# Segment sums with bf16 one-hot matrices and values in three bf16 parts, and an earlier source index in the segment maximum

## What was changed

In the sums the one-hots, their transposes and the identity become bf16; the transposition becomes a product with the identity. The table of the tiles and the values of each chunk are split into three bf16 parts whose sum is the f32 value, the products are taken with all three parts side by side (24 columns for 8, 60 for 20), and VectorE adds the three parts of each result out of PSUM. In the largest values the word is split into source and destination ahead of the wait for the transposes, and the mask is made at the old place; one semaphore counts the spreads of all slots in place of four.

```diff
                 dve.wait_ge(word_in[s], (i + 1) * 16)
                 nc.vector.tensor_scalar(source[s], word[s], 8, None, ALU.logical_shift_right)
                 nc.vector.tensor_scalar(low[s], word[s], 255, None, ALU.bitwise_and).then_inc(source_ready, 1)
+            def compare_low(i, s):
                 dve.wait_ge(source_ready, i * N + (s + 1))
                 nc.vector.tensor_tensor(other[s], b.iota.unsqueeze(1).broadcast_to([P, EQ, P]),
                                         low[s].unsqueeze(2).broadcast_to([P, EQ, P]),
...
+                    dve.wait_ge(other_ready, i * N + (s + 1))
+                    dve.wait_ge(got_in[s], (i + 1) * (16 * EQ))
+                    take_apart(i + 1, s)
                     dve.wait_ge(turned[s], i + 1)
                     tile = dve.value_load(tiles_i[0:1, bass.ds(i * N + s, 1)], min_val=0, max_val=TILES - 1)
                     nc.vector.tensor_reduce(best[s], psum[:, 4 * (s % 2):4 * (s % 2) + 4, :], AX.X,
                                             ALU.max).then_inc(best_ready[s % 2], 1)
-                    dve.wait_ge(spread_ready[s], i + 1)
-                    dve.wait_ge(got_in[s], (i + 1) * (16 * EQ))
-                    take_apart(i + 1, s)
+                    dve.wait_ge(spread_ready, (i + 1) * N + s)
+                    compare_low(i + 1, s)
...
-    hot = [carve(at + 512 * s, [EQ, P]) for s in R]
-    at += 512 * SUM_SLOTS
-    hot_t = [carve(at + 512 * s, [EQ, P]) for s in R]
-    at += 512 * SUM_SLOTS
+    hot = [carve(at + 256 * s, [EQ, P], BF16) for s in R]
+    at += 256 * SUM_SLOTS
+    hot_t = [carve(at + 256 * s, [EQ, P], BF16) for s in R]
+    at += 256 * SUM_SLOTS
+    parts = [carve(at + 128 * s, [EQ, 3, W], BF16) for s in R]
+    at += 128 * SUM_SLOTS
+    looked = [carve(at + 32 * s, [EQ, 2 * HEADS]) for s in R]
+    at += 32 * SUM_SLOTS
+    whole = [carve(at + 32 * s, [W]) for s in R]
+    at += 32 * SUM_SLOTS
+    ident_bf = carve(at, [P], BF16)
+    info_p = carve(at + P // 2, [TILES, 3, 2 * HEADS], BF16)
+    at += P // 2 + TILES * 3 * HEADS
+    rest = carve(at, [TILES, 2 * HEADS])
...
+    def in_parts(split, v, left, step):
+        if step == 0:
+            return nc.vector.tensor_copy(split(0), v)
+        if step == 1:
+            return nc.vector.tensor_tensor(left, v, split(0), ALU.subtract)
+        if step == 2:
+            return nc.vector.tensor_copy(split(1), left)
+        return nc.vector.tensor_tensor(split(2), left, split(1), ALU.subtract)
...
+            for step in range(4):
+                t.then(in_parts(lambda k: info_p[:, :, k, :], info, rest, step))
+            t.then(nc.vector.tensor_copy(ident_bf, b.ident))
...
-                    t = Tally(dve, z_step, base=(first + s) * 3)
-                    e = psum[:, 4 + s, 0:32].rearrange("p (q f) -> p q f", q=EQ)
+                    t = Tally(dve, z_step, base=(first + s) * 4)
+                    e = looked[s]
+                    t.then(nc.vector.tensor_reduce(
+                        e, psum[:, 4 + s, 0:SUMS_AT].rearrange("p (q k f) -> p q f k", q=EQ, k=3), AX.X, ALU.add))
                     t.then(nc.vector.tensor_tensor(z[s], got[s][:, :, 0:HEADS], e[:, :, 0:HEADS], ALU.add))
                     leaky(dve, t, z[s])
                     t.mark(nc.vector.tensor_tensor(z[s], z[s], e[:, :, HEADS:], ALU.subtract))
                         got[s][:, :, HEADS:HEADS + GAT].rearrange("p q (h e) -> p q h e", h=HEADS),
                         value[s][:, :, 0:HEADS].unsqueeze(3).broadcast_to([P, EQ, HEADS, EXPERTS]),
                         ALU.mult).then_inc(value_ready, 1)
+                for step in range(4):
+                    for s in R:
+                        if step == 0:
+                            dve.wait_ge(value_ready, first + (s + 1))
+                        else:
+                            dve.wait_ge(split_step, first * 4 + (step - 1) * N + (s + 1))
+                        in_parts(lambda k: parts[s][:, :, k, :], value[s], value[s], step).then_inc(split_step, 1)
                 for s in R:
                     dve.wait_ge(summed, first + (s + 1))
-
+                    nc.vector.tensor_reduce(
+                        whole[s], psum[:, 4 + s, SUMS_AT:SUMS_AT + 3 * W].rearrange("p (k f) -> p f k", k=3), AX.X,
+                        ALU.add).then_inc(made_whole, 1)
+                for s in R:
+                    dve.wait_ge(made_whole, first + (s + 1))
                     dve.wait_ge(added, first + (s + 1))
                     tile = dve.value_load(tiles_i[0:1, bass.ds(first + s, 1)], min_val=0, max_val=TILES - 1)
                     a = sums[:, bass.ds(tile, 1), :].rearrange("p o f -> p (o f)")
-                    nc.vector.tensor_tensor(a, a, psum[:, 4 + s, 32:32 + W], ALU.add).then_inc(added, 1)
+                    nc.vector.tensor_tensor(a, a, whole[s], ALU.add).then_inc(added, 1)
...
-                        last = nc.tensor.transpose(psum[:, s, q * P:(q + 1) * P], hot[s][:, q, :], b.ident)
+                        last = nc.tensor.matmul(psum[:, s, q * P:(q + 1) * P], hot[s][:, q, :], ident_bf,
+                                                start=True, stop=True)
                     last.then_inc(turned, 1)
                 for s in R:
                     pe.wait_ge(copied, first + (s + 1))
-                    pe.wait_ge(z_step, first * 3)
+                    pe.wait_ge(z_step, first * 4)
                     pe.wait_ge(added, first + 1)
                     tile = pe.value_load(tiles_i[0:1, bass.ds(first + s, 1)], min_val=0, max_val=TILES - 1)
                     for q in range(EQ):
-                        last = nc.tensor.matmul(psum[:, 4 + s, 8 * q:8 * q + 8], hot_t[s][:, q, :],
-                                                info[:, bass.ds(tile, 1), :].rearrange("p o f -> p (o f)"),
+                        last = nc.tensor.matmul(psum[:, 4 + s, 24 * q:24 * q + 24], hot_t[s][:, q, :],
+                                                info_p[:, bass.ds(tile, 1)].rearrange("p o k f -> p (o k f)"),
                                                 start=True, stop=True)
                     last.then_inc(looked_up, 1)
                 for s in R:
-                    pe.wait_ge(value_ready, first + (s + 1))
+                    pe.wait_ge(split_step, first * 4 + 3 * N + (s + 1))
                     for q in range(EQ):
-                        last = nc.tensor.matmul(psum[:, 4 + s, 32:32 + W], hot[s][:, q, :], value[s][:, q, :],
+                        last = nc.tensor.matmul(psum[:, 4 + s, SUMS_AT:SUMS_AT + 3 * W], hot[s][:, q, :],
+                                                parts[s][:, q].rearrange("p k f -> p (k f)"),
```

More of the change, by code:

```diff
@@ L1954, in segment_max @@
     got_in = of_slots("got_in")
-    spread_ready, turned = of_slots("spread_ready"), of_slots("turned")
+    spread_ready, turned = sem("max_spread_ready"), of_slots("turned")
     best_ready = [sem(f"max_best_ready{n}") for n in range(2)]
@@ L2005, in _ @@
                 take_apart(0, s)
+            for s in R:
+                compare_low(0, s)
             t = Tally(dve, counted_step)
@@ L2031, in _ @@
             rounds = act.value_load(loops_i[0:1, 1:2], min_val=1, max_val=MOST)
+            act.sem_inc(spread_ready, N - 1)
             with act.Fori(0, rounds) as i:
@@ L2041, in _ @@
                                                         bias=got[s][:, q, h:h + 1], scale=MASKED)
-                    last.then_inc(spread_ready[s], 1)
+                    last.then_inc(spread_ready, 1)
         @block.tensor
@@ L2049, in _ @@
                 for s in R:
-                    pe.wait_ge(spread_ready[s], i + 1)
+                    pe.wait_ge(spread_ready, (i + 1) * N + s)
                     pe.wait_ge(best_ready[s % 2], i * (N // 2) + s // 2 if s >= 2 else i * (N // 2))
@@ L2065, in _ @@
                     pool.wait_ge(source_ready, i * N + (s + 1))
-                    pool.wait_ge(spread_ready[s], i)
+                    pool.wait_ge(spread_ready, i * N + s)
                     pool.wait_ge(store_out[s], i * 16)
@@ L2100, in segment_sum @@
     at += 80 * SUM_SLOTS
-    hot = [carve(at + 512 * s, [EQ, P]) for s in R]
-    at += 512 * SUM_SLOTS
-    hot_t = [carve(at + 512 * s, [EQ, P]) for s in R]
-    at += 512 * SUM_SLOTS
+    hot = [carve(at + 256 * s, [EQ, P], BF16) for s in R]
[12 more added lines that the diff above has]
+    rest = carve(at, [TILES, 2 * HEADS])
+    at += TILES * 2 * HEADS
     less = carve(at, [TILES, HEADS])
@@ L2113, in segment_sum @@
         sem_("z_step"), sem_("exp_ready"), sem_("value_ready"), sem_("summed"), sem_("added"))
-    counted_exp = sem_("counted_exp")
+    counted_exp, split_step, made_whole = sem_("counted_exp"), sem_("split_step"), sem_("made_whole")
     sorted_c = b.sorted_d.rearrange("(c p q) o -> c p (q o)", p=P, q=EQ)
@@ L2117, in segment_sum @@
     MOST = (MAX_CHUNKS + N) // N
+    SUMS_AT = EQ * 3 * 2 * HEADS
     def chunk(view, c):
@@ L2202, in _ @@
```

(8 more changed lines are left out.)

## The program it belongs to

```python
h = (x_flat @ W_gat).reshape(M, HEADS, NUM_EXPERTS)      # HEADS = 4, NUM_EXPERTS = 4
a_src = (h * att_src).sum(-1)
a_dst = (h * att_dst).sum(-1)
e = jax.nn.leaky_relu(a_src[src] + a_dst[dst], negative_slope=0.2)
e_max = jax.ops.segment_max(e, dst, num_segments=M)
ee = jnp.exp(e - e_max[dst])
denom = jax.ops.segment_sum(ee, dst, num_segments=M)
alpha = ee / (denom[dst] + 1e-16)
msg = h[src] * alpha[:, :, None]
agg = jax.ops.segment_sum(msg, dst, num_segments=M).reshape(M, HEADS * NUM_EXPERTS) + b_gat
```

## Baseline

| what | us |
|---|---|
| median time of 3 runs | 25,983.9 |
| profiled execution | 25,979.5 |
| its span | 25,977.8 |
| largest values, first gather to end of stage | about 23,595 to 24,608 |
| sums, 47 rounds | about 24,615 to 25,545 |
| sums: VectorE, one equality of 128x512 (L2179) | 0.686 |
| sums: VectorE, one step of 128x16 (L2187, L2189) | 0.171 |
| sums: ScalarE, one copy of 128x512 out of PSUM (L2249) | 0.598 |
| experts: weight load of 68x128 bf16 (L1608) | 0.098 |
| sums: granted TensorE clock, share of full speed | 0.50 |

### One profiled run, no edit

One profiled execution on the slowest core, in us unless ns is written; L12 is line 12 of the kernel. 1 busy time (PEld: TensorE's weight loads), 2 busy tenths in 40 slices (PEclk: granted clock), 3 DMA queues, 4 the chain that ended last, 5 costly groups with the idle time before them and its releaser, 6 DMA issues. The chain is left out here.

```text
span 25977.8 us, 619175 instructions
## 1 busy us (share of the span) xinstructions
PE 23098.4 (89%) x255215; PEld 10544.6 (41%) x255216; DVE 23898.1 (92%) x21685; ACT 20330.4 (78%) x26898; POOL 4007.8 (15%) x1536
## 2 busy tenths in 40 slices
PE   2688999999999999999999999999999999964583
PEld 1453344434434433443344334433433443423583
DVE  8883999999999999999999999999999999996535
ACT  1577888888888888888888888888888888856810
POOL 0002999990000000000000000000000000005600
PEclk6899999999999999999999999999999999986755
DMA  2000000000000000000000000000000000001104
GB/s 90 20 2 18 6 7 8 8 7 7 8 13 7 8 7 7 7 7 7 14 7 8 7 7 7 8 7 14 7 7 7 7 7 8 7 7 18 18 10 159
DMA packets 410197, 383.17 MB, mean 15 GB/s; under 512 B 185732, under 2 KB 367504, under 8 KB 405712
## 3 DMA queue, kind: packets, MB, share of 16 engines
q1 hardware_dynamic: 323362, 295.61, 3.6%
q0 software_dynamic: 49024, 10.52, 0.5%
q10 hardware_dynamic: 35120, 38.02, 0.4%
HBM read 188.29 MB, written 155.66 MB: 13 GB/s over the span
## 5 line engine op out<-in xcount | busy, mean ns | idle before, releaser
L1813 ACT ACTIVATE z<-psum 128x1024 f32<-128x1024 f32 x11286 | 11309.9, 1049 | 1170.7 <-PE psum L1557 1150.6
L1557 PE MATMUL psum<-z,net 32*32 32x512 f32 (+2 forms) x142272 | 10888.5, 600 | 174.4 <-issue 102.7
L1720 DVE TENSOR_TENSOR arena<-arena 128x1024 f32<-128x1024 f32 (+9 forms) x4906 | 10098.4, 2058 | 399.8 <-ACT arena L1809 395.8
L1721 DVE TENSOR_TENSOR arena<-arena 128x1024 f32<-128x1024 f32 (+9 forms) x4906 | 10094.9, 2058 | 0.0
L1557 PE MATMUL psum<-cst,net 32*32 32x512 f32 (+2 forms) x70720 | 6627.0, 601 | 65.5 <-issue 30.7
L1813 ACT ACTIVATE cst<-psum 128x1024 f32<-128x1024 f32 x5610 | 5917.5, 1055 | 44.7 <-PE psum L1557 40.3
L1557 PEld LDWEIGHTS psum<-z,net 32*32 32x32 f32 (+2 forms) x142272 | 2794.2, 112 | 6251.0 <-issue 6116.2
L2071 POOL DMA_INDIRECT arena<-table_d,arena x752 | 774.1, 1029 | 17939.3 <-DVE arena L1995 17732.1
L1901 POOL DMA_INDIRECT sorted_d<-word_s,place_s x768 | 3226.4, 4201 | 249.9 <-issue 232.2
L1557 PEld LDWEIGHTS psum<-cst,net 32*32 32x32 f32 (+2 forms) x70720 | 1694.0, 112 | 3360.7 <-issue 3161.8
L1551 PE MATMUL psum<-rows,arena 128*128 128x256 f32 x8192 | 1953.6, 393 | 152.4 <-ACT arena L1809 52.0
(11 more groups left out here) (252 smaller groups left out, 13171.9 us busy)
## 6 DMA issues: line engine op xcount, KB each, us to landing
y_d<-ys SPq DMA_DIRECT2D x256, 256.0 KB, 2.1
arena<-y_d SPq DMA_DIRECT2D x64, 1024.0 KB, 5.5
arena<-in_x SPq DMA_DIRECT2D x34, 512.0 KB, 5.1
x<-in_x SPq DMA_DIRECT2D x65, 256.0 KB
xnt_d<-arena SPq DMA_DIRECT2D x32, 512.0 KB, 3.1
hk_d<-arena SPq DMA_DIRECT2D x32, 512.0 KB, 4.3
arena<-hk_d SPq DMA_DIRECT2D x4, 4096.0 KB, 13.6
x_d<-x SPq DMA_DIRECT2D x64, 256.0 KB, 2.6
```

Of the source, the lines that this page charges most:

```text
L1557: last = nc.tensor.matmul(bank[to:to + width, to_bank, :], b.net[rr, first:first + width], flat[rr, chunk * BANK:(chunk + 1) * BANK], star ...
L1720: nc.vector.tensor_tensor(hi_out, hi_in, lo_in, ALU.max)
L1721: return nc.vector.tensor_tensor(lo_out, hi_in, lo_in, ALU.min)
L1813: last = nc.scalar.activation(flat, bank, ACT.Abs)
```

## A guess before measuring

GpSimd's gathers were to pace the largest values, VectorE's chain (14.0 us) or the next transfers (14.2 us) each sums round: 25,984 - 20 (index) - 263 (rounds) + 5 (table split) = 25,706 us, range 25,640 to 25,785.

## On the chip

Run time went down by 0.69%.

The kernel took 25,806.5 us (median of 4 runs, 25,792.4 to 25,808.6) against 25,984.9 us of the kernel before (4 runs, 25,977.5 to 25,988.9): 178.4 us less, a ratio of 0.9931 with a 95% interval of 0.9916 to 0.9946. The forecast was 25,706 us with a range of 25,640 to 25,785: the direction was right, the gain 100 us too large.

The account below looks back on a forecast made before the run.

Parts of the forecast that it names:

- 16 bf16 products: Sums: 16 products fall from 7 us to about 1.7 us a round and hide behind other engines.
- the additions: End of a sums round on VectorE: four reductions and four additions with tile loads take 2.3 us.
- VectorE's chain: Sums: VectorE carries the round after the change; its operations and waits come to 14.0 us.
- The wait for the first look-up: Sums, VectorE's chain: the look-up wait takes 0.6 us a round.
- The look-up chunks: Sums, VectorE's chain: four chunks of one reduction and three steps take 3.4 us a round.
- The splits: Sums, VectorE's chain: sixteen new split steps at 0.17 us each take 2.7 us a round.
- the waits for the exponential: Sums, VectorE's chain: 0.4 us a round waiting for the exponential; the wait for the products another 0.9 us.
- The transfers' bound: Sums: next round's transfers start at about 8 us, last issued 4.5 us later, about 2 us to land; round 14.2 us.
- The early index: Largest values: earlier source index removes GpSimd's waits, hidden in gathers over 1.00 us: 22 us, counted as 20 us saved.
- The base of the round: Sums before the change: a round took 19.8 us, the base from which the saving was counted.
- 263 us for the rounds: Sums: a round falls from 19.8 to 14.2 us, times 47 rounds, 263 us saved.
- 5 us for splitting the table once: Sums: splitting the table into parts once adds 5 us.

## Review

### Why the forecast was right in direction and too large

**The main cause.** The sums by token became 171.5 us shorter (954.7 to 783.2 us in the traces; the whole kernel 178.4 us) because their products run on bf16 elements. TensorE, 85% busy at a granted clock of 0.50 before, had set the two long parts of each round: 16 look-ups and 16 sums took 6.9 and 7.0 us, 32 weight loads of 0.217 us each. After, the 16 loads of the sums take 0.83 us. With the whole new arrangement kept and only the type put back to f32, the kernel took 26,255.5 us, 245.8 us more than before: 25.9 us a round against 16.3, so the type is worth at least 9.6 us a round in this arrangement (the f32 kernel had a granted clock of 0.61 in the sums, this one 0.50). Part of that is given back on VectorE: with one bf16 part in place of three a round took 13.9 us and the kernel 308.8 us less than before, so the two other parts cost about 115 us (2.45 us x 47). With the early source index alone undone the kernel still took 185.5 us less than before, so the gain is not the index's. In the traces the f32 loads of the sums follow each other every 0.213 us and the bf16 ones every 0.05 us. The forecast put 16 bf16 products at about 1.7 us, by 0.098 us a load; 0.98 was measured, and VectorE does not wait for them.

**The step that failed: the additions.** The forecast put four reductions and four additions with their tile loads at 2.3 us a round; they took 5.19 us (24,905.00 to 24,910.19 in the trace). The reductions took 0.82 us, so the forecast left 0.37 us for an addition with its wait and its read; the additions took 4.4 us, 1.1 each. Each waits for the one before, then reads its tile number into a register, then adds, and VectorE is idle for 0.72 to 1.05 us ahead of each. The reads stand in its instruction stream there, each a load of 0.30 us and two register steps of 0.06 and 0.19 us:
```profile
L2248 DVEq FUSED_REGOPS  x8: 57/127/190, 24905.7 to 24909.6; - x8
L2248 DVEq TENSOR_LOAD <-arena x4: 299/304/314, 24905.8 to 24909.3; - x4
```
With the four reads moved behind the equality operations, additions came 0.40 us apart, a round took 14.2 us and the kernel 288.2 us less than before. With no reads at all it was 287.6 us. These equal times alone do not show that early reads are hidden, since both rounds end on the transfers; the wait for the first look-up shows it, which was 1.45 us with the early reads and 1.49 us without.

The price could be read in the kernel before. There the last product of a round ended at 25,016.34 us and the last addition began at 25,017.22, 0.88 us later, with its read in between; with f32 elements and a reduction without a read in the addition's place, 0.04 us lay between (25,012.30 and 25,012.34). The other three reads of a round lay beside TensorE's next products.

**The rest of the round.** The forecast of 14.0 us for VectorE's chain was 2.3 us short of the 16.3 measured. Masks and equality (2.8 us), the values' products (0.6) and the end of the loop (0.3) came out as said. The wait for the first look-up was 1.49 us and not 0.6: TensorE reads its first tile number only behind the last chunk's transposition, from 24,913.6 to 24,914.4 us, while ScalarE's copy of the first chunk had ended at 24,912.80. The look-up chunks took 3.87 and not 3.4 us, since TensorE reads a tile number ahead of each, so that a look-up comes every 1.0 us. The splits were quicker, 2.1 and not 2.7 us, and the waits for the exponential (0.4) and for the sums (0.9) did not arise, for the last slot's work hides behind the other three. These deviations nearly cancel (+1.4 and -1.9 us); the additions are the difference.

**The transfers' bound.** The forecast's second figure, 14.2 us a round by the landing of the next words and rows, was not reached by the change, which ended 2.1 us later on its additions. Where the reads were moved or dropped, the round came to that figure, with VectorE idle 0.62 and 0.91 us ahead of the fourth mask for its transfer. That it fits so closely is in part luck: with the reads moved, the values began 8.9 us into the round and not 8, the last transfer landed 1.8 us after the start of its issue and not 2, and the last mask stood 0.95 us behind the first and not 0.3.

**The early index.** The forecast saved 20 us by reading all of the gathers' time above 1.00 us as waits for the index. The stage became 7.4 us shorter, and the gathers themselves only 5.2 us (774.1 to 768.9 us); with the index back at its old place they took 774.1 us again. The index was hardly waited for: before, all but three of the 751 gaps between gathers were about 0.30 us long, whether the profile names the index for them or not, and those three were 0.5, 0.8 and 1.0 us. What the long gathers have in common is VectorE's mask, the operation of 128x512 that compares the destinations and follows the index at once in the kernel before. One long gather of each kernel with the mask ahead of it, before first:
```profile
24591.03 0.69 DVE L1997 TENSOR_TENSOR arena<-cst,arena 128x512 f32<-128x512 f32 x1
24591.32 1.27 POOL L2071 DMA_INDIRECT arena<-table_d,arena  x1 [0.30 <-DVE arena L1995]
```
And after:
```profile
24573.59 0.68 DVE L2000 TENSOR_TENSOR arena<-cst,arena 128x512 f32<-128x512 f32 x1
24573.70 1.44 POOL L2080 DMA_INDIRECT arena<-table_d,arena  x1 [0.30 <-issue]
```
The mask still had 0.40 us to run when the first gather began, and 0.57 us at the second: both took 0.87 us more than that. So it is for 70 of the 71 gathers of before that took over 1.05 us, and for 63 of 65 after: they began inside a mask and took 0.86 to 0.92 us plus the rest of it. The change made the index early but left the mask where gathers still begin inside it, so most of the 22 us stayed. No run left the mask out, so what the rest would have given is not measured. That GpSimd sets the pace of this stage held: after, its gathers and the 0.30 us between them fill 998 of the 1,028 us. The 7.4 us are uncertain in size: the stage took 1,027 to 1,034 us in the five kernels with the early index and 1,035 and 1,037 us in the two without, so the early index gave 1 to 10 us.

**The base of the round.** The round of before was read as 19.8 us from an end of the stage at about 25,545 us; its loop ran from 24,623.2 to 25,567.3 us, 20.1 us a round. With the right base the forecast would have been 13 us lower still, further from the result.

In terms of the sum: 20 us for the index were about 7, 263 us for the rounds were 176 ((20.09 - 16.35) x 47), and 5 us for splitting the table once were 4 (11 us before the loop, 15 after).

### What to carry to other kernels

When a bottleneck engine is made several times faster, add up the next chain instruction by instruction, and count its register reads: a read that lay beside another engine's work is exposed once that work is short, here four times a round with 0.7 to 1.05 us of idle time each, 3.7 us in all, where all sixteen bf16 products of the sums took 0.98 us. Put such reads beside long operations of the engine that reads, as the 2.5 us of equality operations here, not behind a wait for its own last result. And before a long operation's excess is booked as a wait for the releaser that the profile names, look whether operations with no such releaser are as long, and what another engine was running when each began.

### What the runs showed of the hardware that was not expected

- A read of a register value from memory on VectorE cost 0.7 us behind a wait for the operation before (0.94 us between two additions with it, 0.22 without). Four such reads cost nothing beside 2.5 us of equality operations and the wait behind them (wait for the look-up 1.45 us with them, 1.49 without).
- At a granted clock of 0.50 the f32 loads of the sums' loop followed each other every 0.213 us, whether the product had 8, 20, 24 or 60 columns. The bf16 ones of the same size came every 0.027 us with 20 or 24 columns and every 0.05 us with 60. A product with the f32 identity had 32 loads for 16 blocks (6.39 us), where the f32 transposes had 16 (3.27 us).
- A gather that GpSimd began inside VectorE's mask operation of 128x512 (0.69 us, 0.68 after the change) took as much longer as the mask had left. All 70 of before and all 62 of after that began at least 0.05 us into a mask with over 0.18 us of it left were long, up to 1.51 us; one of after that met three masks in a row took 2.85 us. Of the other gathers, 1 of 682 and 3 of 690 took over 1.05 us. None of the 314 gathers of before, and of the 320 after, that began inside VectorE's 2.29 us reduction out of PSUM and outside a mask took over 1.01 us.
